# One ring of raw buffers for two weight matrices, and a different order at the start and around the bias

**Trace summary.** How to read it: one execution, slowest core, us unless ns; L and a number is a source line. 1 busy time by engine, 2 the same in 40 slices (tenths; PEclk the granted TensorE clock), 3 DMA queues, 4 the chain that set the end, 5 groups by cost and what they waited for, 6 DMA issues and landing times.

```text
span 391.8 us, 5980 instructions
## 1 busy us (share of the span) xinstructions
PE 365.1 (93%) x2096; PEld 335.0 (86%) x2096; DVE 154.2 (39%) x432; ACT 90.4 (23%) x200; POOL 51.1 (13%) x61
## 2 busy tenths in 40 slices
PE   0797999995899999999999999999999999999995
PEld 0797998884788899989989889889899899899894
DVE  3648860999411116340340350350341341242221
ACT  2433331221021124113022122121131131131121
POOL 2000000000011002302032022032032032032000
PEclk9999899999699999999999999999999999999999
DMA  8567524020005002011421511521421431331102
GB/s 229 149 199 174 163 39 120 16 55 0 0 27 180 1 2 60 0 55 31 125 98 30 158 63 30 138 83 30 127 93 30 115 106 30 114 96 42 54 26 81
DMA packets 30359, 31.05 MB, mean 79 GB/s; under 512 B 12006, under 2 KB 26378, under 8 KB 30346
## 3 DMA queue, kind: packets, MB, share of 16 engines
q1 hardware_dynamic: 29674, 30.10, 26.7%
q10 hardware_dynamic: 672, 0.79, 0.7%
HBM read 21.29 MB, written 9.58 MB: 79 GB/s over the span
## 4 chain that ended last, share of the span: by engine, by line
PE 73%; DVE 12%; DMA 7%; SPq 5%; issue 1%; ACT 1%; ACTq 0%; DVEq 0%
PE ps L369 15%; PE ps L371 15%; PE ps L370 15%; PE ps L415 6%; PE ps L414 6%; PE ps L457 6%; PE ps L417 5%; DMA stage<-in_L_cond_W 5%; DVE stage L731 5%; DVE stage L691 2%; SPq L210 1%; DVE w0m L713 1%; DMA languages<-in_itok_B 1%; DVE w0m L708 1%; DVE z_ar L731 1%
## 5 line engine op out<-in xcount | busy, mean ns | idle before, releaser
L369 PE MATMUL ps<-w_hi,w0m 128*128 128x256 f32 (+2 forms) x208 | 69.9, 336 | 16.1 <-DVE w0m L708 12.5
L371 PE MATMUL ps<-w_hi,w0m 128*128 128x256 f32 (+2 forms) x208 | 68.9, 331 | 0.0
L370 PE MATMUL ps<-w_lo,w0m 128*128 128x256 f32 (+2 forms) x208 | 68.9, 331 | 0.0
L369 PEld LDWEIGHTS ps<-w_hi,w0m 128*128 128x128 f32 x208 | 40.6, 195 | 18.8 <-DVE w_lo L695 16.4
L341 POOL TENSOR_TENSOR xT_lo<-stage,xT_hi 128x512 fp32r<-128x512 f32 x16 | 20.7, 1294 | 211.3 <-ACT xT_hi L557 210.1
L370 PEld LDWEIGHTS ps<-w_lo,w0m 128*128 128x128 f32 x208 | 40.6, 195 | 2.2
L371 PEld LDWEIGHTS ps<-w_hi,w0m 128*128 128x128 f32 x208 | 40.5, 195 | 2.1
L557 ACT ACTIVATE w_hi<-stage 128x512 fp32r<-128x512 f32 (+2 forms) x26 | 19.0, 761 | 54.9 <-PE ps L449 34.0
L744 DVE SCALAR_TENSOR_TENSOR h_nat<-ps,h_part 128x16 f32<-128x16 f32 x16 | 2.8, 175 | 72.7 <-ACT h_part L557 72.7
L739 DVE STREAM_TRANSPOSE stage<-stage 128x1024 f32<-128x1024 f32 x16 | 19.8, 1240 | 27.5 <-DMA stage<-in_x 27.5
L341 POOL TENSOR_TENSOR w_hi<-stage,w_hi 128x512 fp32r<-128x512 f32 x16 | 20.7, 1294 | 66.2 <-ACT w_hi L557 65.0
(11 more groups left out here) (125 smaller groups left out, 749.9 us busy)
## 6 DMA issues: line engine op xcount, KB each, us to landing
stage<-in_x SPq DMA_DIRECT2D x64, 128.0 KB, 2.9
out_y<-stage SPq DMA_DIRECT2D x15, 512.0 KB, 2.7
stage<-in_L_cond_W SPq DMA_DIRECT2D x58, 128.0 KB, 3.0
b0w<-bw_scratch SPq DMA_DIRECT2D x32, 72.5 KB, 2.3
bw_scratch<-stage SPq DMA_DIRECT2D x2, 512.0 KB, 3.0
stage<-in_L_cond_W ACTq DMA_DIRECT2D x6, 128.0 KB, 3.9
stage<-in_L_cond_A SPq DMA_DIRECT2D x4, 128.0 KB, 2.9
stage<-in_L_cond_lora_Bs SPq DMA_DIRECT2D x8, 64.0 KB, 2.0
```

The source lines that it names most:

```text
L369: nc.tensor.matmul(out_, x_hi, w_hi, start=first, stop=False, skip_group_check=shared)
L370: nc.tensor.matmul(out_, x_hi, w_lo, start=False, stop=False, skip_group_check=shared)
L371: return nc.tensor.matmul(out_, x_lo, w_hi, start=False, stop=last, skip_group_check=shared)
```

**Timings so far.**

| | before |
|---|---|
| time, median of 3 runs | 394.18 us (393.22 to 394.39) |
| profiled execution, time and span | 393.63 us, 391.8 us |
| TensorE busy | 365.1 us (93%) |
| VectorE busy | 154.2 us (39%) |
| ScalarE busy | 90.4 us (23%) |
| mean granted clock of TensorE | 0.987 |

**Task.**

```python
# layer 0: a dense matrix, a bias, one LoRA adapter per batch row (rank 16)
x = x + (x @ W0.T + bias0 + 2 * (x @ A0[id]) @ B0[id])
# layer 1: a dense matrix and eight LoRA experts (rank 16), of which a router picks two
logits = x @ Wr.T + 5 * one_hot(language)
gates = softmax over the two largest logits, zero elsewhere
x = x + (x @ W1.T + 2 * sum_e gates[e] * (x @ A1[e].T) @ B1[e].T)
```

**Change tried.** W0's three raw buffers and W1's two become one ring of six, which both matrices take in the order of their loads: W1 tile 0, W0 chunk 0, W1 tile 1, W0 chunks 1 to 7, W1 tiles 2 to 9. b0_raw and b1_raw take other stage buffers. TensorE sums W0's chunk 0 with one tile of W1 at a time (128 columns), and the other chunks as before. The conversion of the language ids moves from ahead of the bias to the end of VectorE's setup, and the bias steps are divided differently among the `m_low` steps.

```diff
-        W0_RAW, W1_RAW, W1_TURNED = stage[0:3], stage[3:5], stage[5:7]
-        b0_raw, b1_raw, bw_hi, bw_lo, z = stage[7], stage[0], stage[1], stage[2], stage[3]
+        RAW, W1_TURNED = stage[0:5] + stage[7:8], stage[5:7]
+        b0_raw, b1_raw, bw_hi, bw_lo, z = stage[0], stage[7], stage[1], stage[2], stage[3]
...
+        def w1_place(u):
+            return (0, 2)[u] if u < 2 else KT + u
+        def w0_place(k):
+            return k + 2 if k else 1
+        def raw(place):
+            return RAW[place % len(RAW)]
...
# sync engine
+            def raw_free(place):
+                earlier = place - len(RAW)
+                for u in range(W1_LOADS):
+                    if w1_place(u) == earlier:
+                        sp.wait_ge(w1_turned, u + 1)
+                for k in range(KT):
+                    if w0_place(k) == earlier:
+                        sp.wait_ge(w0_lo_done, k + 2)
...
-            for u in range(2):
-                load_blocks(sp, W1_RAW[u][:, :], w1[u * P:(u + 1) * P, :], w1_in[u], NEAR)
+            load_w1(sp, 0, NEAR)
             load_w0(sp, 0, NEAR)
+            load_w1(sp, 1, NEAR)
+            load_w0(sp, 1)
...
-            for k in range(1, 3):
+            for k in range(2, KT):
+                raw_free(w0_place(k))
                 load_w0(sp, k)
-            for k in range(3, KT):
-                next_w0(k)
-            for u in range(2, W1_LOADS):
-                load_w1(u)
+            for u in range(2, OT + 1):
+                raw_free(w1_place(u))
+                load_w1(sp, u)
+            raw_free(w1_place(OT + 1))
+            load_router_and_bias(OT + 1)
             sp.wait_ge(ids_in, 16)
+            sp.wait_ge(w1_turned, 5)
...
-            sp.wait_ge(w0_lo_done, KT + 1)
+            sp.wait_ge(w1_turned, W1_LOADS)
             sp.dma_start(b1_raw[:, :].rearrange("p (e n) -> p e n", e=E),
                          lora_b1.rearrange("e (p j) r -> p e (j r)", p=P)).then_inc(b1_in, 16)
-            sp.wait_ge(w1_turned, W1_LOADS)
             load_x(0, 0)
-            sp.wait_ge(b0_turned, 2)
+            sp.wait_ge(b1_ordered, 1)
             load_x(1, 1)
...
# TensorE
-            pe.wait_ge(w1_lo_done, 2)
-            for k in range(KT):
-                if k:
-                    pe.wait_ge(w0_lo_done, k + 2)
+            for u in range(2):
+                pe.wait_ge(w1_lo_done, u + 1)
                 for m in range(KT):
-                    if k == 0 and m % (KT // 2) == 0:
+                    if u == 0 and m % (KT // 2) == 0:
                         pe.wait_ge(w0_lo_done, 1 + m // (KT // 2))
+                    three(ps[:, m // 2, m % 2 * F + u * P:m % 2 * F + (u + 1) * P], *w0_part(m, 0), w1_hi[:, 0, w1_columns(u)],
+                          w1_lo[:, 0, w1_columns(u)], first=(u == 0 and m % 2 == 0), last=(u == 0), shared=(u == 1 or m % 2 == 1))
+            for k in range(1, KT):
+                pe.wait_ge(w0_lo_done, k + 2)
+                for m in range(KT):
                     last = three(ps[:, m // 2, m % 2 * F:(m % 2 + 1) * F], *w0_part(m, k), w1_hi[:, k, 0:F], w1_lo[:, k, 0:F],
...
# ScalarE
             w1_high(0)
+            w0_high(0)
             w1_high(1)
-            for k in range(KT):
+            for k in range(1, KT):
                 w0_high(k)
...
# VectorE
             w1_turn(0)
+            w0_add_one(0)
+            w1_low(0)
+            w0_low(0)
             w1_turn(1)
-            w1_low(0)
-            w0_add_one(0)
+            w0_add_one(1)
             w1_low(1)
-            w0_low(0)
-            for k in range(1, KT):
+            for k in range(2, KT):
                 w0_add_one(k)
-                if k > 1:
-                    w0_low(k - 1)
+                w0_low(k - 1)
...
-            set_language_bias()
             dve.wait_ge(w1_turned, W1_LOADS)
...
+            add_bias(0, 3)
             m_low(0)
-            add_bias(0, 3)
+            add_bias(3, 6)
             m_low(1)
-            add_bias(3, 9)
+            add_bias(6, 11)
             m_low(2)
-            add_bias(9, 2 * KT)
+            add_bias(11, 2 * KT)
...
             turn_x(1, 1, 0)
+            set_language_bias()
             stack_h(0, 0)
             gate(0, 0, 0)
```

More of the change, by code:

```diff
@@ L94, in build @@
         ids_in, languages_in, bias_turned = sem("ids_in"), sem("languages_in"), sem("bias_turned")
-        w0_in = [sem(f"w0_in{s}") for s in range(3)]
-        w1_in = [sem(f"w1_in{s}") for s in range(2)]
+        raw_in = [sem(f"raw_in{s}") for s in range(len(RAW))]
         b0_in, b1_in, a0_in = sem("b0_in"), sem("b1_in"), sem("a0_in")
@@ L126, in build, with raw_arrived @@
         W1_LOADS = OT + 2
+        def w1_place(u):
[4 more added lines that the diff above has]
+            return RAW[place % len(RAW)]
+        def raw_arrived(place):
+            return 64 * (place // len(RAW) + 1)
         def w1_columns(u):
@@ L147, in w0_source @@
         def w0_source(k):
-            return W0_RAW[k % 3][:, :].rearrange("p (a k j) -> p k a j", a=4, k=KT)
+            return raw(w0_place(k))[:, :].rearrange("p (a k j) -> p k a j", a=4, k=KT)
         def w0_target(low, k):
@@ L209, in load_w0, with load_w1, load_router_and_bias @@
                 first = D // 4 * a + 32 * k
-                queue.dma_start(W0_RAW[k % 3][32 * a:32 * a + 32, :], w0[first:first + 32, :]).then_inc(w0_in[k % 3], 16)
+                queue.dma_start(raw(w0_place(k))[32 * a:32 * a + 32, :], w0[first:first + 32, :]
+                                ).then_inc(raw_in[w0_place(k) % len(RAW)], 16)
+        def load_w1(queue, u, groups=ALL):
+            load_blocks(queue, raw(w1_place(u)), a1_rows if u == OT else w1[u * P:(u + 1) * P, :],
+                        raw_in[w1_place(u) % len(RAW)], groups)
         @block.sync
         def _(sp):
[L214 to L229, removed]
+            def load_router_and_bias(u):
+                slot, arrived = raw(w1_place(u)), raw_in[w1_place(u) % len(RAW)]
+                for a in range(4):
+                    columns = slice(D // 4 * a, D // 4 * (a + 1))
+                    sp.dma_start(slot[32 * a:32 * a + E, 0:D // 4], w_router[:, columns]).then_inc(arrived, 16)
+                    sp.dma_start(slot[32 * a + E:32 * a + E + 1, 0:D // 4],
+                                 bias0[columns].rearrange("(o n) -> o n", o=1)).then_inc(arrived, 16)
+            def raw_free(place):
[6 more added lines that the diff above has]
+                        sp.wait_ge(w0_lo_done, k + 2)
             def slot_id(b):
@@ L459, in lora1 @@
                     last.then_inc(y1_summed, 1)
-            pe.wait_ge(w1_lo_done, 2)
-            for k in range(KT):
-                if k:
-                    pe.wait_ge(w0_lo_done, k + 2)
+            for u in range(2):
+                pe.wait_ge(w1_lo_done, u + 1)
                 for m in range(KT):
-                    if k == 0 and m % (KT // 2) == 0:
+                    if u == 0 and m % (KT // 2) == 0:
                         pe.wait_ge(w0_lo_done, 1 + m // (KT // 2))
+                    three(ps[:, m // 2, m % 2 * F + u * P:m % 2 * F + (u + 1) * P], *w0_part(m, 0), w1_hi[:, 0, w1_columns(u)],
[3 more added lines that the diff above has]
+                for m in range(KT):
                     last = three(ps[:, m // 2, m % 2 * F:(m % 2 + 1) * F], *w0_part(m, k), w1_hi[:, k, 0:F], w1_lo[:, k, 0:F],
-                                 first=(k == 0 and m % 2 == 0), last=(k == KT - 1), shared=(m % 2 == 1))
+                                 first=False, shared=True)
                     if k == KT - 1 and m % 2 == 1:
@@ L506, in _ @@
             pe.wait_ge(z_done, 1)
+            pe.wait_ge(consts_made, 1)
             pe.wait_ge(bw_lo_done, 2)
@@ L600, in y_out @@
                     copy(outs[s][:, columns], bank[:, 0:columns.stop - columns.start]).then_inc(out_done, 1)
-            for u in range(2):
-                load_blocks(act, W1_RAW[u][:, :], w1[u * P:(u + 1) * P, :], w1_in[u], FAR)
+            load_w1(act, 0, FAR)
             load_w0(act, 0, FAR)
+            load_w1(act, 1, FAR)
             w1_high(0)
+            w0_high(0)
             w1_high(1)
-            for k in range(KT):
+            for k in range(1, KT):
                 w0_high(k)
@@ L672, in w1_add_one @@
             def w1_add_one(u):
-                dve.wait_ge(w1_in[u % 2], 64 * (u // 2 + 1))
+                dve.wait_ge(raw_in[w1_place(u) % len(RAW)], raw_arrived(w1_place(u)))
                 group = slice(32 * (u // 2), 32 * (u // 2) + 32)
-                first = W1_RAW[u % 2][group, P * (u % 2):P * (u % 2) + 32]
+                first = raw(w1_place(u))[group, P * (u % 2):P * (u % 2) + 32]
                 diagonal = bass.AP(tensor=first.tensor, offset=first.offset,
@@ L686, in w1_turn @@
                 else:
-                    dve.wait_ge(w1_in[u % 2], 64 * (u // 2 + 1) + (64 if u == OT + 1 else 0))
```

(5 more changed lines are left out.)

**Predicted.** TensorE was taken to bound the kernel nearly everywhere, so its standstills count: 5.0 us for W1, 8.7 us for xT_lo and 0.7 us at the start sum to 14.4 of 394.2 us, giving 379.8 us, range 377 to 384.

**Outcome.** New time over old: 0.9747, so faster.

The changed kernel takes 383.64 us (median of 4 runs, 383.18 to 384.03) where the kernel before takes 393.70 us beside it: a ratio of 0.9747, 95% interval 0.9720 to 0.9773. It is faster by 10 us. The profiled execution took 383.34 us, with a span of 381.5 us, 10.3 us less than before.

The account below looks back on a forecast made before the run.

Parts of the forecast that it names:

- The wait for W1's tiles: TensorE's setup stop for W1's row tiles: six shared buffers remove 3.6 us and 1.4 us of lower clock, 5.0 us.
- The wait for xT_lo: TensorE's setup stop for xT_lo: ids last and earlier W1 remove 6.2 us and 2.5 us of lower clock, 8.7 us.
- The start: TensorE's first matmul comes about 3 us sooner; W1's later second tile and chunk 0's narrower matmuls leave 0.7 us.
- The other side: Setup: half clock through W0's chunks, LoRA loads hold ScalarE, xT_lo stays late; ends at 396 us; chance of slower 0.02.

**Why the prediction was right, and where its sum was off.**

**The main cause.** The ring of six buffers, with its load order, ends both stops of TensorE in the setup, and that alone makes the kernel faster: with the ring and its load order only, the kernel took 380.86 us against 393.05 us, 12.2 us less, and TensorE had neither wait left. The ring and the load order were not tried apart. The change as a whole took 383.42 us beside it, because the two passes over W0's first chunk cost 2.6 us. The language conversion at the end added nothing that the runs show: with the ring and one pass over that chunk, the ratio to the kernel before is 0.9683 with it (95% interval 0.9626 to 0.9741) and without it (0.9643 to 0.9724).

**The wait for W1's tiles: right, and worth a little more.** The forecast said the loads were held back by their buffers and that six shared ones would have the tiles ready in time, worth 3.6 us and 1.4 us of lower clock behind them. In the changed kernel that wait is absent and the granted clock between 35 and 50 us is 1.00 instead of 0.89. With the new order on VectorE alone, and the old buffers, the wait (3.0 us in one piece) and the 0.89 were still there. The traces put it at about 5.9 us: from its first matmul to the product with xT_lo, TensorE needed 80.6 us in the kernel before (12.46 us to about 93.0 us, where it would have started that product without the stop) and 74.6 us with the ring and its load order only (14.06 to 88.69 us).

**The wait for xT_lo: right in size, with one of two reasons.** The forecast put the 6.2 us and 2.5 us of slower matmuls down to VectorE's 10.23 us wait for the ids, which the moved conversion would end. Both went: from about 93.0 us on, the changed kernel gains 8.8 us. But with the conversion left where it was and the ring in place, the wait went as well: the ids were issued at 48.57 us instead of 61.98 us, VectorE waited 1.06 us for them, and the time was 384.43 us, within 1 us of the whole change. The ids were late because the sync engine issues in order and was held up by the weights' buffers ahead of them, for 17.6 us in all, and for 4.9 us with the ring. The reverse also holds: with the old buffers, the moved conversion and the new division of the bias steps took the kernel to 385.96 us, without a wait for xT_lo. Two cures for one wait are paid once.

**The start: the mis-sized term.** The forecast counted a gain of 0.7 us from starting with one tile of W1: 3 us for the earlier first matmul, less 2.3 us for 48 narrow matmuls in place of 24 wide ones and for W1's second tile, which is split later. The start lost about 4.4 us instead. TensorE reached the product with xT_lo at 91.55 us, where before it would have started it at about 93.0 us (the last matmul ahead of the stop starts at 92.84 us, and they are 0.18 us apart). That is 1.5 us sooner, although the end of the wait for W1 was worth 5.9 us. The loss has two parts. The two passes cost 2.6 us, by the median times of the whole change and of the kernel with the ring only (2.9 and 3.4 us by two traces of the whole change). W1's second tile costs 1.6 to 1.7 us: even in one pass TensorE waits for its low part and starts at 14.06 or 14.18 us instead of 12.46 us.

The step that was mis-sized is the price of 48 narrow matmuls for 24 wide ones. A 128-column matmul started 0.213 us after the last, as one of 256 columns did beside it, so the first chunk took 10.3 us instead of 4.5 us. It was not the slow start alone: with one product in mid-setup cut into 128-column pieces, these were 0.111 us apart against 0.118 us for 256 columns, and the product took 10.67 us instead of 5.58 us.

The Trainium skill, "TensorE: Matmul & The Clock Gate", section "Back-to-back issue gap", gives an isolated matmul of N columns a gap of N / 1.2 ns at the lower level of the clock and N / 2.4 + 2.5 ns at the upper, which for 128 columns makes an estimate of 107 and 56 ns. For a sustained stream of weight loads and matmuls the same section of the Trainium skill gives about 81 ns at 128 columns. These runs disagree for this kernel's fp32r operands, at 213 and 111 ns, and the measurement decides.

**The other side.** The forecast's way to a slower kernel had two parts. The start at the slow pace did happen: matmuls stayed 0.213 us apart until 22.9 us. The late xT_lo did not: ScalarE made M's first high part when TensorE had summed it, at 56.96 us, and was not held by LoRA loads. With 8.8 us gained in the middle the first part could not turn the result.

**The sum.** The forecast was 14.4 us: 5.0 for W1, 8.7 for xT_lo and 0.7 for the start. The measured spans differ by 10.3 us: 5.9 and 8.8 us gained, 4.4 us lost. The mechanism of both stops held, and the start accounts for the missing 4 us. That the range of 377 to 384 us still held the 383.64 us, close to its upper end, is partly luck: the start fell short by 5 us, and W1's wait brought 0.9 us more than counted.

**What to carry to other kernels.**

When an engine stalls on a small late input, look at the queue that issues it: an in-order queue that waits for buffers of something larger delays all that stands behind, and freeing the buffers can cure both. Before a first operation is split so as to start sooner, price the pieces by their spacing in the trace, not by their size, and ask when the next stage starts rather than when the first instruction does. Where a change has two cures for the same wait, test each alone: here one of them could have been left out, and a third part cost 2.6 us.

**What the runs showed of the hardware.**

With fp32r operands and a weight load for each, a matmul of 128 moving columns and one of 256 cost nearly the same: 0.213 us each at the start, and 0.111 against 0.118 us in the middle of the setup. 0.213 us is 256 columns at 1.2 GHz. Which of the load and the operand type sets this price was not tried.

That slow pace at the start is not in the profile's granted clock, which reads 1.00 between 9 and 23 us; it is seen only in the start times. How long it lasts differed: 3.5 us from the first matmul in the kernel before, 3.5 and 6.1 us in two kernels with the ring and the same one-pass loop, and 12.7 to 14.9 us in four traces with two passes. In the changed kernel it was 13.2 us: 128-column matmuls filled the first 10.3 us, and the pace rose 2.9 us into the wider ones. Narrow matmuls did not lower the pace where it was already full. What decides the moment at the start was not tried and stays open.

The weights' transfers tolerated being issued far ahead: their median time from issue to landing rose from 3.0 to 7.0 us, while the traffic between 9 and 23 us rose from 175 to 236 GB/s.
